# A sequence of its own for each kind of turn, and products on a cleared tile

### Which function is being tuned?

```python
x = L0_attn_x                                  # (8, 256, 128) float32
x = x + _L0_attn_ref(_layernorm(x, axis=-1), ...)
x = x + _L0_ffn_ref(_layernorm(x, axis=-1), ...)
...
# attention: 4 memories, top 2, capacity 128 of 256 tokens, 4 heads, gated linear attention
probs = jax.nn.softmax(x @ w_gate, -1)
rw, sel = jax.lax.top_k(probs, TOPK)
rw = rw / rw.sum(-1, keepdims=True)
tx, trunc, sorted_idx, mask = _transform(x, routing_mask, sel)
...
def step(Smat, inp):
    qt, kt, vt, gt = inp
    Smat = Smat * jnp.exp(gt)[..., None] + kt[..., None] * vt[..., None, :]
    o = jnp.einsum('...k,...kv->...v', qt, Smat)
    return (Smat, o)
...
o = o_rout + o_sh
g = (x @ w_g).reshape(b, s0, NUM_HEADS, HDV)
o = o * jax.lax.rsqrt(jnp.mean(o * o, -1, keepdims=True) + EPS) * norm_w
o = o * (g * jax.nn.sigmoid(g))
return o.reshape(b, s0, DV) @ w_o
...
# experts: 8 of 128x128 and 128x128, all computed, top 2 weighted
h = jax.nn.relu(jnp.einsum('nd,edh->neh', xf, W1) + b1)
y = jnp.einsum('neh,ehd->ned', h, W2) + b2
out = jnp.einsum('ned,ne->nd', y, w)
```

### What was edited?

The function `iteration` of each engine becomes five: `opening_turn` (turn 0), `second_turn` (1), `turn` (2 to 5, the loop), `next_to_last_turn` (6) and `last_turn` (7). Each does the same work as `iteration` did with the flags of that turn, in an order of its own. TensorE also gets `keep_awake`, which multiplies a tile of zeros (`ew`, 128x128) by itself into the bank `MEM`: 11 times ahead of the first real work, 23 times within the prologue, 4 times in turn 0 and 3 times in turn 1. `project` waits for the readers of two banks in the first turns. VectorE, GpSimd and ScalarE have such functions too; shown is TensorE's part up to the loop.

```diff
--- before.py
+++ after.py
@@ -363,14 +363,14 @@
 
 
 
-        def schedule(eng, prologue, iteration, epilogue):
+        def schedule(eng, prologue, opening_turn, second_turn, turn, next_to_last_turn, last_turn, epilogue):
             prologue()
-            iteration(0, late=False, before=False, following=True, ahead=True)
-            iteration(1, late=False, before=True, following=True, ahead=True)
+            opening_turn(0)
+            second_turn(1)
             with eng.Fori(2, B - 2) as b:
-                iteration(b, late=True, before=True, following=True, ahead=True)
-            iteration(B - 2, late=True, before=True, following=True, ahead=False)
-            iteration(B - 1, late=True, before=True, following=False, ahead=False)
+                turn(b)
+            next_to_last_turn(B - 2)
+            last_turn(B - 1)
             epilogue(B - 1)
 
...
 
         @block.tensor
         def _(pe):
             mm = nc.tensor.matmul
 
-            for s in PE_STEPS:
+            def keep_awake(products):
+
+                for _ in range(products):
+                    mm(MEM[:, 0:P], ew[:].rearrange("p e n -> p (e n)"), ew[:].rearrange("p e n -> p (e n)"), start=True, stop=True)
+
+            pe.wait_ge(cleared, 6)
+            keep_awake(4)
+            for s in PE_STEPS[0:8]:
                 s.credit(pe)
+            keep_awake(4)
+            for s in PE_STEPS[8:]:
+                s.credit(pe)
+            keep_awake(3)
             pe.wait_ge(early_in, 16)
             pe.wait_ge(cleared, 9)
 
@@ -1293,6 +1491,11 @@
                     pe.wait_ge(*qkz_in.after(b, PAIRS[p - 1]))
                 if p == NP - 1:
                     pe.wait_ge(*xt_in.after(b, "own"))
+                if bank is NEAR:
+                    pe.wait_ge(*near_in.after(b - 1, "near"))
+                    pe.wait_ge(*turn_in.after(b - 1, "t1"))
+                if bank is VP:
+                    pe.wait_ge(*v_in.after(b - 1, PAIRS[1]))
                 for n in range(3):
                     for u in range(2):
                         m = weights_of(p, u)
...
@@ -1540,78 +1743,194 @@
 
             def prologue():
                 turn_tokens(0)
+                keep_awake(1)
                 token_rows(0)
                 decay_weights()
                 turn_tokens(1)
                 token_rows(1)
+                for step, products in (("sum", 2), ("top", 2), ("indexf", 2), ("rden", 2)):
+                    pe.wait_ge(*gate.after(0, step))
+                    keep_awake(products)
                 rank(0)
                 pe.wait_ge(w_z_in, 1)
                 pe.wait_ge(late_in, 16)
                 first_decays(NP - 1)
                 first_projections(NP - 1)
                 gather(0)
+                keep_awake(2)
                 first_decays(0)
                 first_decays(1)
                 rank(1)
                 first_projections(0)
                 first_projections(1)
+                pe.wait_ge(*decay.after(0, "ln"))
+                keep_awake(2)
+                pe.wait_ge(*decay.after(0, "decay"))
+                for j in range(0, C, 2):
+                    pe.wait_ge(*within.after(0, f"cp{j}"))
+                    keep_awake(2)
+                pe.wait_ge(*within.after(0, "e1"))
+                keep_awake(2)
+                pe.wait_ge(*within.after(0, "q32"))
                 near_scores(0, False)
 
-            def iteration(b, late, before, following, ahead):
-                def expert(e):
-                    if late:
-                        hidden_and_y(b - 2, e)
-
-                values(b, range(0, 1), late)
-                values(b, range(1, 2), late)
+            def stay_awake(b, products):
+
+                pe.wait_ge(*v_in.after(b, PAIRS[-1]))
+                keep_awake(products)
+
+            def opening_turn(b):
+                gather(b + 1)
+                values(b, range(0, 1), False)
                 turn_places(b)
-                values(b, range(2, NP), late)
-                if following:
-                    gather(b + 1)
+                values(b, range(1, 2), False)
+                values(b, range(2, NP), False)
                 pair_scores(b, 0)
-                if following:
-                    project(b + 1, 0)
-                if late:
-                    first_hidden(b)
-                if before:
-                    turn_out(b - 1)
-                if following:
-                    project(b + 1, 1)
-                expert(0)
-                expert(1)
-                if following:
-                    project(b + 1, 2)
-                if before:
-                    project_out(b - 1)
+                project(b + 1, 0)
+                project(b + 1, 1)
+                project(b + 1, 2)
+                turn_tokens(b + 2)
+                token_rows(b + 2)
                 pair_scores(b, 1)
-                if ahead:
-                    turn_tokens(b + 2)
-                expert(2)
-                expert(3)
-                if ahead:
-                    token_rows(b + 2)
-                cross_state(b, following)
-                expert(4)
-                expert(5)
-                if before:
-                    turn_norm(b - 1)
+                stay_awake(b, 2)
+                cross_state(b, True)
+                stay_awake(b, 2)
+                pair_scores(b, 2)
                 cross_values(b)
-                expert(6)
+                attend(b, False)
+                turn_memories(b)
+                rank(b + 2)
+                token_out(b)
+                near_scores(b + 1, False)
+
+            def second_turn(b):
+                values(b, range(0, 1), False)
+                values(b, range(1, 2), False)
+                turn_places(b)
+                values(b, range(2, NP), False)
+                gather(b + 1)
+                pair_scores(b, 0)
+                project(b + 1, 0)
+                turn_out(b - 1)
+                project(b + 1, 1)
+                project(b + 1, 2)
+                turn_tokens(b + 2)
+                project_out(b - 1)
+                pair_scores(b, 1)
+                cross_state(b, True)
+                token_rows(b + 2)
+                cross_values(b)
+                stay_awake(b, 3)
                 pair_scores(b, 2)
-                if before:
-                    score_experts(b - 1)
-                expert(7)
-                attend(b, late)
+                turn_norm(b - 1)
+                attend(b, False)
+                score_experts(b - 1)
                 turn_memories(b)
                 token_out(b)
-                if before:
-                    turn_weights(b - 1)
-                if ahead:
-                    rank(b + 2)
-                if before:
-                    expert_biases(b - 1)
-                if following:
-                    near_scores(b + 1, late)
+                turn_weights(b - 1)
+                rank(b + 2)
+                expert_biases(b - 1)
+                near_scores(b + 1, False)
+
+            def turn(b):
+                values(b, range(0, 1), True)
+                values(b, range(1, 2), True)
+                turn_places(b)
+                gather(b + 1)
+                values(b, range(2, NP), True)
+                pair_scores(b, 0)
+                project(b + 1, 0)
+                turn_out(b - 1)
+                first_hidden(b)
+                project(b + 1, 1)
+                hidden_and_y(b - 2, 0)
+                turn_tokens(b + 2)
+                hidden_and_y(b - 2, 1)
+                project(b + 1, 2)
+                pair_scores(b, 1)
+                project_out(b - 1)
+                hidden_and_y(b - 2, 2)
+                hidden_and_y(b - 2, 3)
+                token_rows(b + 2)
+                cross_state(b, True)
+                hidden_and_y(b - 2, 4)
+                hidden_and_y(b - 2, 5)
+                turn_norm(b - 1)
+                hidden_and_y(b - 2, 6)
+                cross_values(b)
+                pair_scores(b, 2)
+                score_experts(b - 1)
+                hidden_and_y(b - 2, 7)
+                attend(b, True)
+                turn_memories(b)
+                rank(b + 2)
+                token_out(b)
+                turn_weights(b - 1)
+                expert_biases(b - 1)
+                near_scores(b + 1, True)
+
...
```

More of the change, by code:

```diff
@@ new lines, in opening_turn @@
+            def opening_turn(b):
+                gate_sigmoid(b)
+                in_turn(token_stats(b + 2))
+                in_turn(token_norm(b + 2), chain_starts(b))
+                in_turn(gate_shift(b + 2))
+                in_turn(choose(b + 2), block_decays(b + 1))
+                block_queries(b + 1)
+                half_state(b)
+                in_turn(block_keys(b + 1, range(1, C)))
+                block_product(b + 1, C - 1)
+                in_turn(place(b + 2), chain_all(b + 1))
+                spread_queries(b + 1)
@@ new lines, in second_turn @@
+            def second_turn(b):
```

(217 more changed lines are left out.)

94 lines of the change are left out of this document (23 added, 71 removed).

### What did one profiled run look like?

How to read it: one execution, slowest core, us unless ns; L and a number is a source line. 1 busy time by engine, 2 the same in 40 slices (tenths; PEclk the granted TensorE clock), 3 DMA queues, 4 the chain that set the end, 5 groups by cost and what they waited for, 6 DMA issues and landing times.

```text
span 303.9 us, 13110 instructions
## 1 busy us (share of the span) xinstructions
PE 268.4 (88%) x5082; PEld 203.1 (67%) x5082; DVE 228.2 (75%) x968; ACT 187.6 (62%) x513; POOL 44.0 (14%) x44
## 2 busy tenths in 40 slices
PE   0982976995799999999999999999999999999895
PEld 0841464773586778768767777677776877887675
DVE  5669745992778569994999589967996599753765
ACT  3345685767356784769566966688566947554443
POOL 9000042006000420006000600042002300000000
PEclk9997799999569999999999999999999999999999
DMA  7600000000000000000000000000000000000000
GB/s 229 221 1 0 2 4 3 2 2 3 4 3 0 4 2 4 19 1 0 0 17 0 0 0 17 0 0 0 17 0 4 2 19 2 5 5 17 2 17 18
DMA packets 4772, 4.96 MB, mean 16 GB/s; under 512 B 240, under 2 KB 4464, under 8 KB 4608
## 3 DMA queue, kind: packets, MB, share of 16 engines
q1 hardware_dynamic: 4736, 4.46, 4.6%
HBM read 3.41 MB, written 1.05 MB: 15 GB/s over the span
## 4 chain that ended last, share of the span: by engine, by line
PE 81%; ACT 8%; issue 5%; DVE 4%; DMA 1%; DVEq 0%; ACTq 0%
PE bank L1537 10%; PE bank L1508 9%; PE bank L1399 6%; PE bank L1369 5%; PE bank L1473 5%; PE bank L1348 5%; PE bank L1273 5%; PE bank L1301 5%; PE bank L1429 4%; PE bank L1335 4%; PE bank L1385 4%; PE bank L1283 2%; PE bank L1257 2%; PE bank L1524 2%; PE bank L1458 2%
## 5 line engine op out<-in xcount | busy, mean ns | idle before, releaser
L553 DVE SCALAR_TENSOR_TENSOR acc<-bank,ew,acc 128x128 f32<-128x128 f32 x112 | 33.9, 344 | 16.3 <-PE bank L1537 16.0
L1537 PEld LDWEIGHTS bank<-wts,hid 128*128 128x128 f32 x256 | 35.8, 190 | 9.1 <-ACT hid L1066 6.5
L1537 PE MATMUL bank<-wts,hid 128*128 128x128 f32 x256 | 41.4, 284 | 0.4
L1066 ACT ACTIVATE hid<-bank,wts 128x256 f32<-128x256 f32 x64 | 30.8, 481 | 12.9 <-PE bank L1508 12.9
L888 POOL TENSOR_TENSOR sg<-gn,sg 128x256 f32<-128x256 f32 x8 | 5.8, 729 | 210.8 <-DVE sg L562 182.1
L1508 PE MATMUL bank<-xmT,wts 128*128 128x256 f32 x112 | 36.0, 404 | 0.2 <-DVE acc L553 0.2
L1058 ACT ACTIVATE scores<-bank 128x512 f32<-128x512 f32 x48 | 26.2, 608 | 14.4 <-PE bank L1399 14.4
L1399 PE MATMUL bank<-qx,kc 64*32 64x128 f32 x576 | 28.5, 282 | 1.1 <-issue 0.7
L627 DVE TENSOR_TENSOR pq<-ke,qT 128x48 f32<-128x48 f32 (+3 forms) x64 | 23.9, 384 | 0.0
L1385 PE MATMUL bank<-qx,km 64*16 64x32 f32 (+2 forms) x1152 | 20.5, 194 | 2.8 <-issue 2.8
L1369 PEld LDWEIGHTS bank<-cst,near 128*32 128x32 f32 x1536 | 16.0, 112 | 10.3 <-issue 5.8
(11 more groups left out here) (202 smaller groups left out, 589.0 us busy)
## 6 DMA issues: line engine op xcount, KB each, us to landing
wts<-late_dram SPq DMA_DIRECT2D x1, 1677.5 KB, 9.3
out_dram<-acc SPq DMA_DIRECT2D x7, 128.0 KB, 1.8
x_sb<-x_dram SPq DMA_DIRECT2D x1, 768.0 KB, 11.2
cst<-early_dram SPq DMA_DIRECT2D x1, 440.0 KB, 3.3
x_sb<-x_dram SPq DMA_DIRECT2D x2, 128.0 KB, 2.8
b<-b_dram SPq DMA_DIRECT2D x1, 128.0 KB, 3.6
out_dram<-acc_last SPq DMA_DIRECT2D x1, 128.0 KB, 1.8
dw<-decay_dram SPq DMA_DIRECT2D x1, 60.0 KB, 3.4
```

Of the source, the lines that this page charges most:

```text
L553: s = v.scalar_tensor_tensor(out=total[:, t, :], in0=y_bank(b, e)[:, t * D:(t + 1) * D], scalar=expert_weights(b)[:, t, e:e + 1], in1=tota ...
L1066: a.activation(hid[:, e % 2, :], hid_bank(b, e)[:, 0:S], ACT.Relu, bias=b1[:, e:e + 1]).then_inc(hid_in.sem, 1)
L1537: s = mm(y_bank(b, e)[:, t * D:(t + 1) * D], hid[:, e % 2, t * P:(t + 1) * P], W2[:, e, :], start=True, stop=True)
```

### What were the times without the change?

| what | before |
| --- | --- |
| time, median of 3 runs | 305.13 us (304.07 to 305.64) |
| time of the profiled execution | 306.18 us |
| its span | 303.9 us |
| its mean granted clock of TensorE | 0.965 |
| TensorE matmul busy | 268.4 us (88%) |
| VectorE busy | 228.2 us (75%) |
| ScalarE busy | 187.6 us (62%) |
| GpSimd busy | 44.0 us (14%) |
| chain that ended last, by engine | PE 81%, ACT 8%, issue 5%, DVE 4% |

### What was expected?

The prediction took TensorE to bound the kernel and sought the gain ahead of the loop: 4 + 1 + 1 + 1 - 0.5 = 6.5 us, so 305.1 - 6.5 = 298.6 us, between 294.5 and 303.0.

### Did it help?

The edit saved 1.5% of the run time.

The changed kernel takes 300.20 us (median of 18 executions, 298.36 to 304.70) against 304.56 us before (18 executions, 302.73 to 307.17). The ratio is 0.9851, with a 95% interval from 0.9818 to 0.9885: faster by 1.5%, some 4.5 us. A ratio leaves out the executions that lie over 1.5% above the fastest of their kernel, so it is not quite the quotient of the two medians.

The account below looks back on a forecast made before the run.

Parts of the forecast that it names:

- That turn 1 holds the gain, through the clock: Turn 1, granted clock 0.80: low for some 13.6 of 34 us, some 11 us of it busy time full clock would halve.
- The size in turn 1, 4 us for the clock and 1 us for idle time: Turn 1: 4 us saved by a higher clock, 1 us out of 5.8 us of TensorE's idle time.
- 1 us less in turn 0: Turn 0, at full clock but with TensorE idle 5.15 of 23 us: the new order should save 1 us.
- 1 us less at the end of the prologue: End of the prologue, clock 0.53, products following VectorE's keys, busy 5.78 of 6 us: 1 us saved.
- Half a microsecond for products that run late: Added products stand in gaps; 0.5 us charged for those that run late.
- Nothing from the full turns: The five full turns: no gain counted, as TensorE's matmuls are busy 31.76 of 32.50 us in a loop turn.
- The way to the other side: Turn 1's clock falls anyway, the 2.21 us stop being unfillable, and four loop turns lengthen by 0.7 us each: about 306 us.

### Why was the prediction right in its direction and a little too large in its size?

The main cause of the outcome is the new order of turn 1: put in alone, with no product on the cleared tile (multiplications of zeros that only keep TensorE busy), it made the kernel 0.73% faster (301.39 us against 304.24 us beside it), half of the gain, and in its profiled execution turn 1 took 28.7 us instead of 34.0 us. All the orders without the products gave 1.1% (0.9891, interval 0.9809 to 0.9973), the products without the orders nothing (1.0014, interval 0.9957 to 1.0071), and both together 1.5% (0.9851). What the products add to the orders, 0.4%, lies within the intervals and is not shown.

- *That turn 1 holds the gain, through the clock.* Right. Two things are in it. Idle time: at a like amount of low clock, 3.4 and 3.6 us, turn 1 took 28.7 us in the new order without products and 29.8 us in the old order with them, so the order itself is worth some 1.1 us. Clock: in the new order turn 1 took 26.6 to 28.0 us in three profiled executions with no low stretch and 31.5 us in one with 10.1 us of it, so 3.5 us or more hang on the clock. The order doesn't hold the clock by itself: without products, the same order of turn 1 had 3.4 us at the low level in one kernel and 10.1 us in another.
- *The size in turn 1, 4 us for the clock and 1 us for idle time.* Near: the two profiled executions differ by 6.0 us, 4.0 us of it in TensorE's busy time and 2.0 us in its idle time. With the order of turn 1 alone it was 3.8 and 1.5 us.
- *1 us less in turn 0.* This step failed. Turn 0 became 2.2 us longer. It had the full clock at the point where the prediction looked, so nothing was expected to be lost; but with the products in the kernel TensorE stopped twice without a wait, for its next block of instructions, 1.63 and 1.20 us instead of once for 0.94 us, and its clock fell behind the first. Without any product the new order does save time in turn 0, 27.55 us against 29.65 us, twice what was counted; the products took it back and more.
- *1 us less at the end of the prologue.* This step failed too in the profiled execution, 1.0 us longer. The term has two values: with the products the prologue took 25.0 to 25.2 us in two profiled executions and 29.2 to 30.7 us in three, without them 27.4 to 28.3 us in three. A single number between the two was the wrong form for it. The stretch that the prediction read there, 28 to 34 us at a clock of 0.53, lies in turn 0 by the cut used here.
- *Half a microsecond for products that run late.* The wrong term: what the products cost, by the traces, is the stops that they moved into turn 0. Taking the four of turn 0 out left turn 0 at 32.0 us, in one profiled execution.
- *Nothing from the full turns.* Nearly right. Turns 3 to 5 went from 97.5 to 97.3 us together, as TensorE was busy 98% of them. Turn 6 fell from 31.5 to 30.4 us and turn 2 rose by 0.8 us. Over the traces the later orders brought some 0.9 us, which the sum had left out; but one of the three executions with them took 213.9 us from turn 2 on, against 212.0 to 212.5 us in the old order, after a stop and a low clock in turn 6.
- *The way to the other side, that the clock falls in turn 1 all the same because the 2.21 us stop can't be filled and the three products come after it.* Half of it was true. The stop stayed, 2.03 us; it is the wait for the next block of instructions, which no other work fills. And with the orders alone the clock did fall, to 0.84 over the turn. With the products it stayed at 1.00 in turn 1 in each of the three profiled executions that had new order and products together. The price was paid in turn 0. The other half, four loop turns longer by 0.7 us each, came in one of them: turn 2 went from 33.4 to 34.1 us, turn 3 from 32.5 to 32.0 us, and turns 4 and 5 to 32.6 and 32.7 us.

So 6.5 us were forecast and some 4.5 us came. In the profiled pair turn 1 gave more than its 5 us, and the 2 us that were to come from prologue and turn 0 turned into a loss of 3.2 us. That the total lies within the range is in part luck: 1 us more in turn 1 and some 0.9 us from the later orders covered a part of that loss. Of the two means that the prediction named, less idle time and products in the gaps, the first was shown to work; the products gained nothing by themselves.

### What carries over to other kernels?

Where the profile shows a low clock in a stretch whose engine also waits, first put real work ahead of the waits: here that shortened turn 1 by 5.3 us of 34 in one profiled execution and by 2.6 us in another, with no idle products at all. Products that only keep an engine busy move things that the plan doesn't show, the place of a stop or the start of a low stretch, so price them over all stages behind them and over several executions; in the old order they shortened turn 1 by 4.3 us and lengthened turn 0 by 3.9 us. Where an engine stops and waits for nothing that the profile shows, count its instructions up to there: here all 35 such stops of over 0.3 us lay a whole number of 256 instructions apart and were waits for instructions, and a change in the number of instructions ahead moves them. And look for the rest of a gain in the neighbouring stages before calling it lost.

### What did the runs show of the hardware that was not expected?

**The stops without a wait stand a whole number of 256 instructions apart.** Take every stretch of over 0.3 us in which TensorE neither multiplied nor loaded weights and waited for nothing that the profile shows, and count TensorE's instructions ahead of it in the trace (matmuls, weight loads and those of its sequencer). Up to turn 3 there are 29 in the eight profiled executions, behind 705, 961, 1217, 1985, 2241, 2497, 3265 or 3777 instructions: a whole number of 256 apart each time, though in other kernels other work stands at these counts. The six behind the loop also lie a whole number of 256 apart from each other. At each of the 35 the last packet of the instruction queue had 16,384 bytes, and TensorE went on 1.2 to 1.6 us after that packet's end. In the kernel before, the 2.21 us stop of turn 1 stands behind 1985 instructions, the packet ended at 72.11 us and TensorE went on at 73.36 us. In the kernel after, the 1.63 us stop of turn 0 stands behind 961, with 46.64 and 48.00 us. So in these stops TensorE waited for its next block of instructions.

The Trainium skill, page "Runtime: NRT & Kernel Launch", section "Instruction fetch mechanics", has instructions read in blocks of 16 KiB, 256 instructions, at a cost that is "mostly hidden". The traces agree on the block, and on the cost in part: up to the end of turn 1 the kernel after passes ten ends of blocks and stops at three of them, but for 1.2 to 2.0 us. Instructions added ahead, as those of the products on the cleared tile, move the ends of the blocks onto other work: turn 0 had one stop of 0.76 us in the new order with no product, and two of 1.63 and 1.20 us with all of them.

**Two patterns on VectorE and GpSimd go with 4 to 6 us of the prologue.** In the kernel after, VectorE's two instructions that write `xn` took 2.38 us, and in the kernel with the old order from turn 2 on 1.04 us, though they start at the same 5.09 us. Timeline of GpSimd and VectorE (start, us, engine, line, operation), kernel after:

```profile
5.09 2.38 DVE L432 TENSOR_SCALAR xn<-x_sb,mv,rs 128x128 f32<-128x128 f32 x2
5.92 1.40 POOL L916 MEMSET near<- 128x1568 f32 x1
```

and the kernel with the old order from turn 2 on:

```profile
5.09 1.04 DVE L432 TENSOR_SCALAR xn<-x_sb,mv,rs 128x128 f32<-128x128 f32 x2
5.92 1.55 POOL L890 MEMSET near<- 128x1568 f32 x1
```

In the first, `xn` ends 0.15 us after GpSimd's clearing does; in the second it ends first. Both patterns recur: clearing of 1.40 or 1.41 us and `xn` of 2.27 to 2.38 us in three profiled executions, 1.55 us and 0.94 to 1.04 us in five. That one waits for the other is read from these times. The Trainium skill, page "SBUF — State Buffer", section "SBUF: two separate sides", says that VectorE, in its modes that use two ports, and GpSimd share a pair of ports as "an exclusive lock, not a bandwidth split", which goes to the one that starts first. That one blocks the other agrees with the two patterns. Which it is the start times don't tell: by them VectorE starts first in both, at 5.09 to 5.20 us against 5.92 us, and no trace shows the mode. In the kernel after, where VectorE came second, TensorE stood 1.76 us with nothing to do behind its 11 early products, its granted clock then fell to 0.50, and the prologue was 4.0 us longer than in the kernel with the old order from turn 2 on. In the kernel with the products alone, profiled twice, it took 25.04 us in the one pattern and 30.66 us in the other. That the pattern decides the length is argued from these executions, not tested. The five profiled executions with products fell into these two groups, two short prologues and three long ones; no profiled execution without products had the long `xn`.

**A granted clock of 1.00 ahead of the first low stretch can't be taken at its word.** In the kernel before, four products on `w_front` took 1.25 us from 7.52 us on, under a granted clock of 1.00. In the kernel after the same four took 1.25 us at 13.05 us, in a stretch with a granted clock of 0.50. In the kernel with the old order from turn 2 on, with early products and the full clock, they took 0.72 us. First the kernel before, with the stretch around it:

```profile
7.52 1.25 PE L1257 MATMUL bank<-cst,xf 128*128 128x132 f32 x4 [0.47 <-ACT xf L928]
...
7.50:10.00 2.50, 2.48 (x10) 2.24 (x11) 1.48 (x8) 1.26 (x5) 0.00 (x0) 1.00 0.90 354
```

then the kernel with the old order from turn 2 on:

```profile
7.27 0.72 PE L1398 MATMUL bank<-cst,xf 128*128 128x132 f32 x4 [0.25 <-ACT xf L989]
```

and in the kernel after:

```profile
13.05 1.25 PE L1455 MATMUL bank<-cst,xf 128*128 128x132 f32 x4 [0.47 <-ACT xf L1015]
...
12.50:15.00 2.50, 2.03 (x10) 1.95 (x10) 1.12 (x8) 1.09 (x4) 0.73 (x1) 0.50 0.06 16
```

So TensorE most likely ran at the low level (1.2 GHz) in the first part of the old prologue too. That would explain why the products can shorten the prologue from 27.4 to 28.3 us to 25.0 to 25.2 us, although the profile showed hardly any low clock there.
